# Two-layer block: the scan's last step multiplied by C per token, and layer 1's keys and gates projected before its values

### What does this kernel compute?

```python
# layer 0, mixer: L = 1024 tokens, E = 512 channels, N = 16 states
dA = jnp.exp(dt[..., None] * A)
dBu = (dt * h)[..., None] * Bp[:, :, None, :]
def step(s, xs):
    dA_t, dBu_t = xs
    s = s * dA_t + dBu_t
    return (s, s)
_, states = jax.lax.scan(step, s0, (dA..., dBu...))
y = jnp.einsum('lben,bln->ble', states, Cp)
y = y + h * D
y = y * jax.nn.silu(gate)
x = x + gate_mod * jnp.einsum('ble,he->blh', y, out_proj_w)

# layer 0, second part: layernorm, modulation, dense + LoRA of the top 2 of 8 experts
out = jnp.einsum('bsh,oh->bso', x, weight)
logits = jnp.einsum('bsh,eh->bse', x, gate_w)
... softmax, top 2, cw ...
t = jnp.einsum('bsh,erh->bser', x, A_w) * cw[..., None]      # "ranks"
out + LORA_ALPHA * jnp.einsum('bser,eor->bso', t, B_w)

# layer 1: layernorm, modulation, mLSTM with 8 heads
h_in = _rmsnorm(x, norm1_w)
q, k, v = h_in @ wq, h_in @ wk, h_in @ wv                    # 128, 128, 256 wide
o_pre = h_in @ w_og
i_pre = _soft_cap(h_in @ w_ig + b_ig)                        # 8 wide each
f_pre = _soft_cap(h_in @ w_fg + b_fg)
Fcum = jnp.cumsum(log_sigmoid(f_pre), axis=-1)
Dmat = Fcum[..., :, None] - Fcum[..., None, :] + i_pre[..., None, :]
```

### What was edited?

Four things are done.
- The last step of the scan isn't multiplied by a broadcast row of C. PE transposes its states unscaled into four banks, by chunk of tokens; ACT copies them out scaled by C, which is one number per token and thus per partition; DVE adds the sum of the other steps and gates. PE adds the last step but one chunk by chunk, and adds the steps before with a smaller lag.
- Layernorm 2: DVE normalises two of the four chunks of each half and ACT two; statistics of two chunks are taken ahead in each half; ACT's root and norms of the early half stand ahead of its copy of the last gated chunk. The late ranks stand ahead of one dense pair.
- Layer 1: columns of the weights are reordered, keys and gates of four chunks are projected together (144 columns per chunk), and DVE takes them out in one instruction each. The gates of the own chunk are picked out of those of all chunks with a mask.
- Values are projected in pairs later, in place of the dummy matmuls, and ACT takes three of four pairs out; the output gate is copied first and its tanh comes later.

```diff
-ON_DVE = 2, 0, 2
+ON_DVE = 2, 2, 2
+CATCH_UP = 112
@@ PE
             def add_state(i):
                 k, j = i // EC, i % EC
-                if k == STEPS - 1 and j:
-                    pe.wait_ge(s["cmul_last"], j)
-                else:
-                    pe.wait_ge(s["cmul_done"], k + 1)
+                pe.wait_ge(s["cmul_done"], k + 1)
...
+            def add_state_chunk(c):
+                k = STEPS - 2
+                pe.wait_ge(s["cmul_done"], k + 1)
+                for j in range(EC):
+                    last = mm(ps[:, c, j * P:(j + 1) * P], st_ring[:, k % RING, j, c * P:(c + 1) * P], ident[:],
+                              start=False, stop=j == EC - 1, is_transpose=True)
+                last.then_inc(s["sum_done"], 1)
+
+            def last_states(c, blocks):
+                for j in blocks:
+                    last = nc.tensor.transpose(ps[:, LAST_BANKS[c], j * P:(j + 1) * P],
+                                               st_ring[:, (STEPS - 1) % RING, j, c * P:(c + 1) * P], ident[:])
+                if blocks[-1] == EC - 1:
+                    last.then_inc(s["last_T"], 1)
...
+                    lag = LAG - max(0, min(3, (i - CATCH_UP) // 3))
...
-            for n in range(added, TILES):
+            for n in range(added, TILES - 2 * EC):
                 add_state(n)
+            pe.wait_ge(s["mod_raw"], 1)
+            pe.wait_ge(s["scan_done"], TILES - 1)
+            for c in range(HC - 1):
+                last_states(c, range(EC - 1))
+            pe.wait_ge(s["scan_done"], TILES)
+            for c in range(HC - 1):
+                last_states(c, range(EC - 1, EC))
+            add_state_chunk(0)
+            add_state_chunk(1)
+            last_states(HC - 1, range(EC))
+            add_state_chunk(2)
+            add_state_chunk(3)
...
             dense(2)
-            dense(3)
             pe.wait_ge(s["ln_h"], 1 + 3 * KC)
             for c in range(HC, TC):
                 last = ranks_and_logits(c)
             last.then_inc(s["f0_mm"], 1)
+            dense(3)
...
+            def keys_and_gates(c, b):
+                return project(hT[:, :, c * P:(c + 1) * P], wkvif[:, :, 0:KZ], b, (c % 2) * KZ)
+
+            def values(pair):
+                for c in (2 * pair, 2 * pair + 1):
+                    last = project(hT[:, :, c * P:(c + 1) * P], wkvif[:, :, KZ:], V_BANKS[pair], (c % 2) * D)
+                last.then_inc(s["v_mm"], 1)
...
-            keys_and_values(0)
+            for c in range(HC):
+                last = keys_and_gates(c, 2 + c // 2)
+            last.then_inc(s["kz_mm"], 1)
...
-            keys_and_values(1)
-            keys_and_values(2)
+            for c in range(HC, TC):
+                last = keys_and_gates(c, 2 + c // 2)
+            last.then_inc(s["kz_mm"], 1)
...
+            values(0)
...
-            project(TC, hwo, wqo, QK + D, OWN_QO_BANK).then_inc(s["qo_mm"], 1)
-            project(TC, hwo, wkvif, NKV, OWN_KV_BANK).then_inc(s["v_mm"], 1)
+            project(hwo, wqo, OWN_QO_BANK).then_inc(s["v_mm"], 1)
+            project(hwo, wkvif, OWN_KV_BANK).then_inc(s["v_mm"], 1)
+            values(1)
...
-            keep_warm(9, 4)
+            values(2)
             pe.wait_ge(s["fold_ready"], 1)
...
-            keep_warm(5, 4)
+            values(3)
+            pe.wait_ge(s["kT_ready"], 1)
             pe.wait_ge(s["a_ready"], 1)
@@ ACT
             for c in range(HC):
+                act.wait_ge(s["last_T"], c + 1)
+                A(dA_ring[:, c, :], ps[:, LAST_BANKS[c], :], ACT.Copy, scale=bct[:, HC + c, 2 * NS - 1:2 * NS])                    .then_inc(s["last_out"], 1)
+            for c in range(HC - 1):
                 y_out(HC + c, c)
-            act.wait_ge(s["mod_col"], 2)
             ln_root(1, 0)
             early_norm(1)
+            y_out(TC - 1, HC - 1)
+            act.wait_ge(s["mod_col"], 2)
             modulate(1, 0, 0, 2, 3, 4)
             ln_root(1, 1)
+            late_norm(1)
             modulate(1, 1, 0, 2, 3, 0)
...
-            act.wait_ge(s["z_in"], NK)
+            act.wait_ge(s["z_in"], 1)
             A(zt[:], zif[:], ACT.Tanh, scale=1.0 / CAP).then_inc(s["z_act"], 1)
@@ Pool
-                if k < STEPS - 1:
-                    times_c(k)
-                else:
-                    last_times_c(k)
@@ DVE
-            for j in range(1, EC):
-                states = st_ring[:, k % RING, j, :]
-                V.tensor_tensor(states, states, cbc[:, k % RING, :], ALU.mult).then_inc(s["cmul_last"], 1)
-            y_out(1)
-            ln_stats(1, 0)
+            chunk_stats(range(0, 2))
+            dve.wait_ge(s["gate_out"], TC)
+            for c in range(HC):
+                last_state(c)
+                y_out(1, range(c, c + 1))
+                if c == HC - 2:
+                    ln_stats(1, 0, 2)
             early_scale(1)
...
+            def last_state(c):
+                dve.wait_ge(s["last_out"], c + 1)
+                dve.wait_ge(s["sum_done"], TILES - 2 * EC + c + 1)
+                then(V.tensor_tensor(dA_ring[:, c, :], dA_ring[:, c, :], ps[:, c, :], ALU.add))
...
+            gates_in(0)
+            keys_out(0)
+            own_out()
             rms_inverse(1, slice(HC, TC))
...
+            then(gates_in(1))
+            then(V.tensor_tensor(zif[:, 0:TC], zif[:, 0:TC], over(bif[:].unsqueeze(1), [P, TC, 2 * H]), ALU.add))
+            picked = lw[:, 0:2].rearrange("p a c h -> p (a c h)")[:, 0:TC * 2 * H].rearrange("p (c n) -> p c n", c=TC)
+            then(V.tensor_tensor(picked, zif[:, 0:TC], over(pre[:, 2].unsqueeze(2), [P, TC, 2 * H]), ALU.mult))
+            V.tensor_reduce(zif[:, TC, :], picked.rearrange("p c n -> p n c"), AX_X, ALU.add).then_inc(s["z_in"], 1)
+            keys_out(1)
```

More of the change, by code:

```diff
@@ L36 @@
 NKV = QK + D + 2 * H
+KZ = QK + 2 * H
 VE = DV + 1
@@ L317, in adaln_two_layers @@
             "ln_sd": "Act: a half's standard deviations",
-            "ln_scale": "DVE: a half's factors and offsets: first layernorm early, late, then the others' early halves",
+            "ln_scale": "DVE: factors and offsets: first layernorm early, late, second early, late, third early",
             "ln_first": "DVE: an early chunk that DVE normalised",
             "ln_early": "Act: an early chunk that Act normalised",
-            "ln_late": "Act: a late chunk of the first layernorm",
+            "ln_late": "Act: a late chunk of the first or second layernorm",
             "ln_norm": "DVE: a late chunk normalised, second and third layernorm",
@@ L348, in adaln_two_layers @@
             "carry_ready": "Pool: a step's last states of the early half",
-            "cmul_done": "Pool: a step's states times C; of the last step the first block",
-            "cmul_last": "DVE: the last step's other blocks times C",
-            "sum_done": "PE: a block of them added up in PSUM",
+            "cmul_done": "Pool: a step's states times C",
+            "last_T": "PE: a chunk of the last step's states by tokens",
+            "last_out": "Act: the same times C in SBUF",
+            "sum_done": "PE: a block of them added up in PSUM; in the last step but one a chunk",
             "gate_silu": "Act: tanh of half of a chunk of the gate",
@@ L374, in adaln_two_layers @@
             "rinv_ready": "DVE: 1 / root: early, late, own, own with q's and o's factors",
[L375 to L381, removed]
+            "kz_mm": "PE: k and gates of a half",
+            "v_mm": "PE: values of two chunks; after the first pair own queries and output gate, then own k and v",
+            "z_in": "DVE: all gates out of PSUM, and the own chunk's picked",
+            "v_sb": "DVE: values of the first two chunks, then the own chunk's",
+            "k_sb": "DVE: keys of a half",
+            "q_sb": "Act: 1 own queries, output gate and keys, 2-3 values of two chunks, 4 tanh of the gate, 5 last values",
             "z_act": "Act: 1 soft-capped gates, 2 exp(-f), 3 log(1 + exp(-f))",
@@ L503, in _ @@
                 load(dst[:], name, "ld_attn")
-            for k in range(NS + 8, STEPS):
+            for k in range(NS + 8, STEPS - 1):
                 spread_c(k)
@@ L555, in ln_transpose @@
                 elif th:
-                    pe.wait_ge(s["ln_norm"], HC * n)
+                    pe.wait_ge(s["ln_norm"], HC * n - HC // 2)
+                    pe.wait_ge(s["ln_late"], HC)
                 else:
@@ L562, in ln_transpose @@
                     for k in range(KC):
-                        last = nc.tensor.transpose(ps[:, base + 2 * k + th, c * P:(c + 1) * P],
+                        b = base + (k + 2 * th if n == 2 else 2 * k + th)
+                        last = nc.tensor.transpose(ps[:, b, c * P:(c + 1) * P],
                                                    xn[:, th * HC + c, k * P:(k + 1) * P], ident[:])
@@ L807, in _ @@
                 if i >= first and not NS * EC + LAG <= i < NS * EC + LAG + HC - 1:
```

(117 more changed lines are left out.)

78 lines of the change are left out of this document (34 added, 44 removed).

### What did one profiled run look like?

The page is one execution under the profiler, slowest core; times in us unless marked ns, Lnnn a source line. Parts: engine busy times, 40 slices in busy tenths (PEclk is TensorE's granted clock), DMA queues, the critical chain, the costliest instruction groups (busy, mean ns, idle before and its releaser), DMA issues.

```text
span 361.5 us, 5879 instructions; the slowest of 8 cores (354.8 to 361.5 us)
## 1 busy us (share of the span) xinstructions
PE 327.4 (91%) x2237; PEld 257.8 (71%) x2237; DVE 266.8 (74%) x437; ACT 238.8 (66%) x395; POOL 180.3 (50%) x96
## 2 busy tenths in 40 slices
PE   8999998989988999979889999888878979999795
PEld 3544648978877767869778898767756636777684
DVE  2499327988999999999978999844478647432775
ACT  3576459899999899988996999242247443032321
POOL 2030100999999998899999999601000001000132
PEclk9999599999999999999999999999999998999999
DMA  7900005020121121440151210004998000000000
GB/s 195 345 7 0 0 5 118 31 58 37 52 57 54 37 64 58 104 159 24 32 174 57 63 49 15 2 0 109 319 337 306 2 0 1 2 0 0 2 2 16
DMA packets 10972, 26.13 MB, mean 72 GB/s; under 512 B 2592, under 2 KB 3232, under 8 KB 10176
## 3 DMA queue, kind: packets, MB, share of 16 engines
q1 hardware_dynamic: 10656, 25.72, 22.9%
q10 hardware_dynamic: 288, 0.03, 0.1%
HBM read 25.55 MB, written 0.20 MB: 71 GB/s over the span
## 4 chain that ended last, share of the span: by engine, by line
PE 50%; POOL 20%; ACT 12%; DVE 10%; issue 7%; POOLq 0%; DVEq 0%
POOL st_ring L1512 16%; ACT sw L1266 4%; PE ps L719 4%; PE ps L581 4%; ACT dA_ring L1255 4%; PE ps L882 4%; PE ps L535 4%; PE ps L734 3%; PE ps L696 3%; PE ps L627 3%; PE ps L694 2%; PE ps L610 2%; PE ps L1027 2%; PE ps L604 2%; PE ps L563 2%
## 5 line engine op out<-in xcount | busy, mean ns | idle before, releaser
L1512 POOL TENSOR_TENSOR st_ring<-st_ring,cbc 128x2048 f32<-128x2048 f32 x31 | 141.1, 4559 | 4.3 <-DVE st_ring L1713 2.9
L1266 ACT ACTIVATE sw<-uT,bct 128x512 f32<-128x512 f32 x120 | 85.3, 711 | 9.3 <-PE ps L696 7.6
L1255 ACT ACTIVATE dA_ring<-dt_,aneg 128x512 f32<-128x512 f32 x128 | 90.2, 710 | 0.0
L1713 DVE TENSOR_TENSOR_SCAN st_ring<-dA_ring,carry,ps 128x512 f32<-128x512 f32 x64 | 78.1, 1269 | 5.7 <-ACT dA_ring L1255 2.7
L696 PE MATMUL ps<-ident,sw 128*128 128x128 f32 x480 | 73.3, 276 | 6.3 <-DVE st_ring L1713 3.2
L1713 DVE TENSOR_TENSOR_SCAN st_ring<-dA_ring,ps 128x512 f32<-128x512 f32 x64 | 74.4, 1206 | 5.6 <-ACT dA_ring L1255 2.9
L719 PE MATMUL ps<-ident,st_ring 128*128 128x128 f32 x512 | 74.7, 274 | 2.9 <-POOL st_ring L1512 2.8
L719 PEld LDWEIGHTS ps<-ident,st_ring 128*128 128x128 f32 x512 | 60.1, 143 | 8.9 <-issue 4.5
L696 PEld LDWEIGHTS ps<-ident,sw 128*128 128x128 f32 x480 | 55.1, 142 | 11.5 <-DVE st_ring L1713 6.7
L1558 POOL TENSOR_TENSOR g<-hT,g 128x512 f16<-128x512 f32 (+1 forms) x6 | 6.7, 1118 | 46.2 <-DVE g L2039 46.2
L1549 POOL TENSOR_TENSOR ks<-kk,wkt 128x512 f32<-128x512 f32 x1 | 1.6, 1575 | 54.1 <-ACT wkt L1390 54.1
(11 more groups left out here) (328 smaller groups left out, 500.2 us busy)
## 6 DMA issues: line engine op xcount, KB each, us to landing
cbc<-c_rows SPq DMA_DIRECT2D x32, 256.0 KB, 3.2
w<-in_w_dram SPq DMA_DIRECT2D x3, 1600.0 KB, 21.6
x<-in_x_dram SPq DMA_DIRECT2D x2, 512.0 KB, 7.0
wmix<-in_win_dram SPq DMA_DIRECT2D x2, 512.0 KB, 8.8
wg<-in_wg_dram SPq DMA_DIRECT2D x1, 1024.0 KB, 8.1
wu<-in_wu_dram SPq DMA_DIRECT2D x1, 1024.0 KB, 12.0
wd<-in_wd_dram SPq DMA_DIRECT2D x1, 1024.0 KB, 14.1
dt_<-in_wcol_dram SPq DMA_DIRECT2D x1, 768.0 KB, 7.4
```

The source lines that it names most:

```text
L1255: A(dA_ring[:, i % (2 * EC), :], dt_[:, j, half(th)], ACT.Exp, scale=aneg[:, n, j:j + 1])\
L1266: ins = A(sw[:, k % 2, c, :], uT[:, th * HC + c, :], ACT.Copy, scale=bct[:, th * HC + c, n:n + 1])
L1512: tt(states, states, over(cbc[:, k % RING, :].unsqueeze(1), [P, EC, HT]), ALU.mult).then_inc(s["cmul_done"], 1)
L1713: V.tensor_tensor_scan(st_ring[:, r, j, :], dA_ring[:, i % (2 * EC), :], ps[:, 4 + i % 3, :], first, ALU.mult, ALU.add).then_inc(s["scan_d ...
```

### How long did it take before?

| | |
|---|---|
| median of 2 runs | 362.44 us (361.53 to 363.35) |
| profiled execution | 363.38 us |
| its span, slowest core / all cores | 361.5 us / 354.8 to 361.5 us |
| busy share PE, DVE, ACT, POOL | 91%, 74%, 66%, 50% |
| mean granted clock of PE, by core | 0.979 to 0.995 |
| chain that ended last | PE 50%, POOL 20%, ACT 12%, DVE 10%, issue 7% |

### What was predicted before the run?

The prediction saw a chain of short steps handed between engines, none of them full. 362.4 - 4.5 (scan end, layernorm 2, ranks) - 3.4 (layer 1) = 354.5 us, taken as 354.9 for hand-overs; range 352.0 to 359.0 us.

### What happened to the run time?

The edit saved 2.9% of the run time.

| | before | after |
|---|---|---|
| median | 363.02 us (10 runs) | 352.42 us (11 runs, 349.74 to 355.04) |
| ratio, 95% interval | | 0.9709 (0.968 to 0.9737) |
| profiled span, slowest core / all cores | 361.5 / 354.8 to 361.5 us | 350.6 / 344.3 to 350.6 us |
| busy share PE, DVE, ACT, POOL | 91, 74, 66, 50% | 92, 76, 69, 51% |

The kernel became 2.9% faster, 10.6 us. Spans of cores differ by what happened up to the end of the scan and by stretches of lower granted clock, so both profiles are cut at the same instructions and medians of the eight cores are taken, in us. In the experiments some cores had a low clock before the scan's end; they are read by these stretches, which nearly all cores then show alike, and whole times are given only from runs in which no die was slowed.

What follows compares the result with a forecast made beforehand.

Steps and rivals of the forecast that it cites:

- the two chains that become shorter: End of the scan through layernorm 2 and ranks, and layer 1's gates to the maxima's transposes: 4.5 and 3.4 us less.
- First part: End of the scan, layernorm 2 and late ranks: earlier gated chunks, projections and normalisation save about 4.5 us.
- Second part: Layer 1: gates projected first and values replacing dummy matmuls; of 6 us, about 3.4 us reach the maxima's transposes.
- pairs of values ahead of the gates' sums and of the transposes: Layer 1, PE's order: each pair takes 1.9 us ahead of sums and transposes, leaving 3.4 of 6 us.
- The rival that values in place of dummies are the gain: Layer 1: PE's own work sets the stretch; with own-projection gates it stays under 20.6 us. No chance given.
- The table load: Layer 1, ahead of tanh: own gates picked near 286.2 us, but table load and tanh hold the gain to 6 us.
- The dense work that moved behind the late ranks: After the late ranks: grows to about 5.0 us, still just under DVE's choice of experts at 5.3 us.
- The strongest way to a slower kernel: Added ACT and DVE passes (4.9 us) fall on the chain, values delay gates' sums: near 365 us; over 2% slower 0.02.

### Why was the forecast right, and where it was too small?

The forecast said 354.9 us, 7.9 us of gain less a little for hand-overs; the kernel took 352.42 us, 0.4 us above the lower end of the stated range of 352.0 to 359.0 us, and the gain is 10.6 us. The direction and the two chains that become shorter were forecast rightly. Both terms were too small, and of the second one the sizes of its steps were wrong.

- **The main cause: two separate chains became shorter and nothing was given back elsewhere.** From the last scan to the copy of the expert logits the kernel before took 27.55 us and the changed one 22.26 us (5.29 us less). From the first key projection of layer 1 to the transposes of the maxima it took 25.61 and then 20.45 us (5.16 us less), both cut at the starts of PE's matmuls. With only the end of the scan, layernorm 2 and ranks changed, the first stretch took 22.26 us and the second stayed at 25.61 us; with only layer 1 changed, they took 27.55 and 20.45 us. The parts add to 10.45 us. The stretch between them took 16.2 us in both kernels.
- **First part, forecast 4.5 us, measured 5.29 us.** Its pieces were 3.5 us up to the last projection (measured 3.68 us), 0.4 us up to the transposes of the late normalised chunks (0.60 us) and 0.95 us for one dense pair behind the late ranks (1.02 us). These pieces make 4.85 us; the forecast wrote 4.5 us, so 0.35 of the 0.79 us missing are an error of its addition.
- **What carried the first part.** The forecast named two causes, a last step of the scan that lets the first gated chunk out 2.3 us earlier (measured 2.1 us) and the reordered normalisation, and did not say what each is worth. With layernorm 2 and the ranks put back as before, the stretch took 25.75 us, so their reordering is worth 3.5 us; with the old last step and the new layernorm it took 23.99 us, so C per token is worth 1.7 us. With the old order, four norms on ACT (2.08 us) stand between the gated chunks and the last projection whatever came before them: of the 3.68 us by which that projection came earlier, C per token gave 1.80 us and the reordering 1.88 us, and all the rest of the stretch is the reordering's.
- **Second part, forecast 3.4 us, measured 5.16 us.** The failed step is the size of the gain that reaches the maxima. The forecast let 6 us reach the tanh and took 2.6 us back for pairs of values ahead of the gates' sums and of the transposes. Measured, tanh starts 7.0 us earlier and 1.86 us are lost behind it. Of these the values hold 1.58 us: without the matmuls of the values of chunks 4 to 7 the stretch took 18.87 us in place of 20.45 us. The other 0.3 us no run took apart.
- **Why tanh came 7.0 us earlier and not 6 us.** The forecast had the own chunk's gates picked 12.4 us behind the first key projection (286.2 - 273.82 us). They were complete after 11.82 us, 7.2 us earlier than before, and the table load ahead of tanh cost 0.2 us of that, where the forecast left 0.6 us for it (292.82 - 286.2 us, less the 6 us).
- **Why the values held less than 2.6 us.** A pair is in PE's queue ahead of the sums and delays them by 1.4 us (from the end of the last reduction at 285.65 us to 287.07 us). But DVE has its product of queries (1.22 us) to do in that time, so it waits for the sums for 0.86 us only, and its copy of them comes 0.95 us later than without these values. The next pair delays the transposes by 0.6 us. In the chain of waits such a pair takes 1.73 us where the timeline shows 1.89 us, and 16 square sums 1.68 us where the timeline shows 1.84 us, since the end of a group overlaps the start of the next. The Trainium skill, page "TensorE: Matmul & The Clock Gate", section "Back-to-back issue gap", says that the spacing from one matmul to the next in a stream, set by weight loads and matmuls together, is what matters for sustained throughput; the two durations here agree with that. This difference makes 0.3 us for two pairs, a part of the 1.0 us by which the hold was overpriced. The forecast did not show how it came from two pairs of 1.9 us to 2.6 us.
- **The rival that values in place of dummies are the gain.** Dummy matmuls went away too (14 in 3.35 us of busy time), and a kernel that is bound by PE would win from that alone. With PE's order kept and the own chunk's gates taken from its own projection instead of being picked with the mask, the gates were complete 2.3 us later and the stretch from the first key projection to the maxima took 1.44 us more on the cores with an undisturbed clock. PE, freed of the dummies, stood idle for 1.94 us there. So the early gates lead, and PE's own work does not set the stretch there. Picking the own gates by the mask is thus worth 1.44 of the 5.16 us; how the other 3.7 us divide between gates ahead of values and time freed by the dummies was not tested.
- **The table load.** Tanh waits from 280.84 us, when the gates are complete, to 281.71 us for a table load of 1.28 us, which began only at 280.42 us. The Trainium skill, page "ScalarE: Activation LUTs", section "What ACT_TABLE_LOAD costs", gives about 1283 ns for the load itself and about 1380 ns of drain on top. The load agrees with the 1.28 us here; a drain does not show, as tanh starts 0.01 us behind the load, and here the measurement decides. That wait of 0.9 us is why gates that were complete 2.3 us later, with the own chunk's taken from its own projection, cost 1.44 us only.
- **The dense work that moved behind the late ranks was free**, as forecast: it ended at 257.49 us, 0.6 us before the LoRA transposes, and the time from the logits' copy to these transposes stayed at 5.3 us.
- **The strongest way to a slower kernel did not come about.** The added passes of ACT (2.42 us) and DVE run beside PE's transposes and the projections: the first gated chunk came 2.67 us behind the last scan where it was 4.8 us. The gates' sums did stand behind values, for less than the gates had gained.

### To carry over

In a chain of short hand-overs, price each step by its advance in the chain of waits and not by the busy time of its group, and add the pieces up again at the end. Before a delay of one engine is taken off a gain, look what the engine that waits for it still has to do: a delay of 1.4 us cost 0.95 us here. When an early result frees a stage, look at the next in-order queue behind it: here the reordering (normalisation ahead of one copy on ACT and split over two engines, late ranks ahead of a dense pair) was worth 3.5 us, twice the better last step. To start a serial chain of tiny operations early, project only its narrow columns first and let wide, independent work fill the engine's time beside it.

### What did the runs show of the hardware?

- The stretches behind the scan repeat within 0.03 us on most cores, over eight cores and over kernels, so one profile is enough to price a change of 0.2 us if it is read by stretch and both kernels are cut at the same kind of event; the whole time of one kernel ran from 349.74 to 355.04 us. The exceptions are stretches with a lower granted clock.
- A weight load can start ahead of its matmul. The load for the maxima's transposes started 0.22 us before the matmul where values ran ahead of it (289.25 and 289.47 us), and together with it where PE had been idle (299.42 us in the kernel before). A stretch cut at the load moved by 0.2 us for that alone.
- An idle PE may cost more than its idle time. With the own gates taken from their own projection, PE stood idle for 1.94 us, and on four of eight cores the granted clock then fell from 2.4 to 1.2 GHz for a while (0.76 on the mean over 284 to 290 us in one of them, where a core without the fall shows 1.00): a pair of values took 3.40 us instead of 1.89 us and the stretch 1.67 us more. In the changed kernel, where PE idled for 0.5 us at that place, no core showed it there. That the idle time brought it on is not shown. The four cores that were spared there lost as much in the next stretch: their sum of keys times values took 5.49 us where it is 3.80 us at the full clock. With the matmuls of the values of chunks 4 to 7 left out, where PE idled for 1.12 us ahead of the maxima's transposes, seven of eight cores took 5.49 us for that sum. The same fall occurs on single cores of both kernels: before, that sum took 5.42 us on one core (granted clock 0.70) and 3.8 us on six of the others, and in the changed kernel 5.37 us on one core, where PE had idled for 0.5 us.
